# One core: the maximum over partitions of two quantised weights, found by GpSimd instead of two transposes, a row reduction and a matmul

**Trace summary.** One profiled execution on the slowest core, in us unless ns is written; L12 is line 12 of the kernel. 1 busy time (PEld: TensorE's weight loads), 2 busy tenths in 40 slices (PEclk: granted clock), 3 DMA queues, 4 the chain that ended last, 5 costly groups with the idle time before them and its releaser, 6 DMA issues.

```text
span 351.4 us, 14169 instructions
## 1 busy us (share of the span) xinstructions
PE 305.0 (87%) x5246; PEld 258.3 (74%) x5246; DVE 289.8 (82%) x995; ACT 200.0 (57%) x694; POOL 197.0 (56%) x294
## 2 busy tenths in 40 slices
PE   2698778999998998999899989998998998779992
PEld 1687736889887887888798878888887877778232
DVE  4578896688898899889988988897899898895566
ACT  5376552455666665766566666655665666563442
POOL 4002564467766766676676667665766777450013
PEclk9999999999999999999999999998999999999667
DMA  6993000000000000000000000000000000000001
GB/s 201 397 416 145 2 1 3 2 2 3 3 4 3 2 0 0 0 0 0 0 0 0 0 0 0 0 0 0 0 0 0 0 3 3 2 1 2 0 0 62
DMA packets 3219, 11.02 MB, mean 31 GB/s; under 512 B 364, under 2 KB 1268, under 8 KB 2936
## 3 DMA queue, kind: packets, MB, share of 16 engines
q1 hardware_dynamic: 3192, 10.66, 7.9%
HBM read 10.13 MB, written 0.52 MB: 30 GB/s over the span
## 4 chain that ended last, share of the span: by engine, by line
POOL 38%; issue 28%; PE 18%; DVE 10%; ACT 2%; POOLq 1%; DMA 1%; SPq 1%; DVEq 0%; ACTq 0%
POOL silu L1284 19%; POOL hidden_lo L1275 15%; POOL gated L1303 3%; PE p_gu L524 3%; DVE parts L910 2%; PE p_n L603 2%; PE p_rz L480 2%; PE p_ym L587 1%; DVE p_n L900 1%; DMA bias_raw<-biases 1%; PE p_rz L487 1%; DVE ffn_q L1240 1%; DVE addends L904 1%; PE p_rz L595 1%; DVE hidden L961 1%
## 5 line engine op out<-in xcount | busy, mean ns | idle before, releaser
L524 PE MATMUL p_gu<-o_hi,gu_hi 128*128 (+1 forms) x512 | 97.3, 226 | 3.3 <-DVE hidden L961 3.3
L524 PE MATMUL p_gu<-o_hi,gu_lo 128*128 (+1 forms) x512 | 96.8, 225 | 0.0
L524 PE MATMUL p_gu<-o_lo,gu_hi 128*128 (+1 forms) x512 | 96.7, 225 | 0.0
L1284 POOL TENSOR_TENSOR silu<-gate_c,sig 128x512 f32<-128x512 f32 x63 | 81.2, 1288 | 11.3 <-ACT gate_c L791 11.3
L1303 POOL TENSOR_TENSOR gated<-state,gain 128x8 f32<-128x8 f32 x128 | 26.3, 205 | 105.9 <-DVE state L914 105.9
L480 PE MATMUL p_rz<-parts,gru_hi 128*128 128x8 f16 x512 | 46.7, 171 | 23.1 <-DVE parts L910 22.4
L480 PEld LDWEIGHTS p_rz<-parts,gru_hi 128*128 128x128 f16 x512 | 36.0, 98 | 39.4 <-DVE parts L910 33.4
L1275 POOL TENSOR_TENSOR hidden_lo<-hidden,hidden_hi 128x512 f16<-128x512 f32 x55 | 63.9, 1161 | 0.0
L742 ACT ACTIVATE factors<-p_rz 128x32 f32<-128x32 f32 (+1 forms) x133 | 28.3, 213 | 59.5 <-PE p_rz L487 57.1
L524 PEld LDWEIGHTS p_gu<-o_hi,gu_hi 128*128 128x128 f16 x512 | 52.3, 102 | 8.2 <-DVE hidden L961 4.6
L904 DVE TENSOR_TENSOR addends<-z_gate,state 128x16 f32<-128x16 f32 (+1 forms) x133 | 58.3, 438 | 0.0
(11 more groups left out here) (227 smaller groups left out, 912.2 us busy)
## 6 DMA issues: line engine op xcount, KB each, us to landing
gu_f<-gate_up SPq DMA_DIRECT2D x8, 512.0 KB, 14.3
down_f<-down SPq DMA_DIRECT2D x1, 2048.0 KB, 15.9
c_w<-cond_w SPq DMA_DIRECT2D x1, 1024.0 KB, 7.4
gru_f<-gru SPq DMA_DIRECT2D x2, 384.0 KB, 4.2
ffn_sb<-ffn SPq DMA_DIRECT2D x1, 576.0 KB, 9.9
x_tok<-x_tok SPq DMA_DIRECT2D x1, 512.0 KB, 19.7
out<-down_f SPq DMA_DIRECT2D x4, 128.0 KB, 2.0
xT_sb<-xT SPq DMA_DIRECT2D x1, 448.0 KB, 4.7
```

Of the source, the lines that this page charges most:

```text
L524: last = pe.matmul(bank_[:, f * D:(f + 1) * D], (gu_hi, gu_lo, gu_hi)[product][:, e, w], (x_hi, x_hi, x_lo)[product], start=product == 0, ...
L1284: pool.tensor_tensor(silu[:, e % 2, :], gate_c[:, e % 2, :], sig[:, e % 2, :], ALU.mult)\
```

**Timings so far.**

| what | value |
|---|---|
| median of 3 runs | 352.77 us (350.35 to 353.11) |
| the profiled execution: its own time / its span | 353.11 us / 351.4 us |
| mean granted TensorE clock | 0.970 of full speed |
| PE busy | 305.0 us, 87% |
| DVE busy | 289.8 us, 82% |
| ACT busy | 200.0 us, 57% |
| POOL busy | 197.0 us, 56% |
| chain that ended last: POOL / issue / PE / DVE | 38% / 28% / 18% / 10% |

**Task.**

```python
def _quant_per_tensor(x):
    scale = jnp.maximum(jnp.max(jnp.abs(x)), MIN_RANGE) / QP      # one number for the whole tensor
    return (_ste_round(x / scale), scale)

def _qlinear(x2d, w, b):
    xq, sx = _quant_per_tensor(x2d)
    wq, sw = _quant_per_tensor(w)
    out = jnp.matmul(xq, wq.T) + b[None, :]
    return out * (sw * sx)

h = jax.nn.gelu(_qlinear(x.reshape(-1, D), w1, b1), approximate=False)
o = _qlinear(h, w2, b2)
```

**Patch.** The two transposes and the spreading matmul on TensorE go, and so do the row reduction on VectorE and TensorE's extra wait in slot 12. One `partition_all_reduce` of [128, 2] on GpSimd stands in slot 9 of chunk `CHUNKS`, ahead of that slot's `silu`; it writes the maximum over partitions to every partition of `w_amax`. VectorE's remaining steps move to other slots: the two reductions of `ffn_sb` from slots 3 and 5 to 5 and 7, `w_step` and `w_inv` from slot 10 to 11. The two `w_round` and the two `w_q` keep slots 13, 15, 17 and 19.

```diff
-QUANT_DVE = {3: 0, 5: 1, 8: 2, 10: 3, 13: 4, 15: 5, 17: 6, 19: 7}
-QUANT_PE = {7: 0, 9: 1}
+QUANT_DVE = {5: 0, 7: 1, 11: 2, 13: 3, 15: 4, 17: 5, 19: 6}
+QUANT_POOL = 9
...
-            def weight_max(part):
-
-                if part == 0:
-                    pe.wait_ge(wq_dve, 2)
-                    pe.wait_ge(misc_taken, misc_before(CHUNKS) + 2)
-                    pe.transpose(p_misc[0:1, 0:D], w_max[:, 0:1], ident[:, :])
-                    pe.transpose(p_misc[0:1, D:2 * D], w_max[:, 1:2], ident[:, :]).then_inc(wq_pe, 1)
-                else:
-                    pe.wait_ge(wq_dve, 3)
-                    pe.matmul(p_misc[:, 2 * D:2 * D + 2], ones_f[:, :], w_row[:, :], start=True, stop=True)\
-                        .then_inc(wq_pe, 1)
...
                 if s == START + 6 and is_chunk(c - 2):
...
-                    if isinstance(c, int) and c == CHUNKS:
-                        pe.wait_ge(wq_dve, 4)
...
-                if isinstance(c, int) and c == CHUNKS and s in QUANT_PE:
-                    weight_max(QUANT_PE[s])
...
                 elif n == 2:
-                    dve.wait_ge(wq_pe, 1)
-                    dve.tensor_reduce(w_row[:, :], p_misc[0:1, 0:2 * D].rearrange("p (k d) -> p k d", k=2),
-                                      AX_X, ALU.max).then_inc(wq_dve, 1)
-                elif n == 3:
-                    dve.wait_ge(wq_pe, 2)
-                    dve.tensor_scalar(w_step[:, :], p_misc[:, 2 * D:2 * D + 2], MIN_RANGE, 1.0 / QP,
-                                      ALU.max, ALU.mult).then_inc(wq_dve, 1)
+                    dve.wait_ge(wq_pool, 1)
+                    dve.tensor_scalar(w_step[:, :], w_amax[:, :], MIN_RANGE, 1.0 / QP, ALU.max, ALU.mult)\
+                        .then_inc(wq_dve, 1)
+                    dve.wait_ge(wq_dve, 3)
+                    dve.reciprocal(w_inv[:, :], w_step[:, :]).then_inc(wq_dve, 1)
                     dve.wait_ge(wq_dve, 4)
...
+                if isinstance(c, int) and c == CHUNKS and s == QUANT_POOL:
+                    pool.wait_ge(wq_dve, 2)
+                    pool.partition_all_reduce(w_amax[:, :], w_max[:, :], D, bass.bass_isa.ReduceOp.absmax)\
+                        .then_inc(wq_pool, 1)
```

More of the change, by code:

```diff
@@ L273, in build @@
         w_max = sb("w_max", [D, 2])
-        w_row = sb("w_row", [1, 2])
+        w_amax = sb("w_amax", [D, 2])
         w_step = sb("w_step", [D, 2])
@@ L372, in build @@
         wq_dve = sem("wq_dve")
-        wq_pe = sem("wq_pe")
+        wq_pool = sem("wq_pool")
         layer_applied = sem("layer_applied")
@@ L1100, in quant_weights @@
                 elif n == 2:
-                    dve.wait_ge(wq_pe, 1)
-                    dve.tensor_reduce(w_row[:, :], p_misc[0:1, 0:2 * D].rearrange("p (k d) -> p k d", k=2),
-                                      AX_X, ALU.max).then_inc(wq_dve, 1)
-                elif n == 3:
-                    dve.wait_ge(wq_pe, 2)
-                    dve.tensor_scalar(w_step[:, :], p_misc[:, 2 * D:2 * D + 2], MIN_RANGE, 1.0 / QP,
-                                      ALU.max, ALU.mult).then_inc(wq_dve, 1)
+                    dve.wait_ge(wq_pool, 1)
[3 more added lines that the diff above has]
+                    dve.reciprocal(w_inv[:, :], w_step[:, :]).then_inc(wq_dve, 1)
                     dve.wait_ge(wq_dve, 4)
[L1109 to L1112, removed]
+                elif n < 5:
+                    k = n - 3
                     dve.tensor_scalar(w_round[:, k, :], ffn_sb[:, k * F:(k + 1) * F], w_inv[:, k:k + 1], ROUND,
@@ L1115, in quant_weights @@
                 else:
-                    k = n - 6
-                    dve.wait_ge(wq_dve, 6 + k)
+                    k = n - 5
+                    dve.wait_ge(wq_dve, 5 + k)
                     dve.tensor_scalar(w_q[:, k, :], w_round[:, k, :], -ROUND, None, ALU.add).then_inc(wq_dve, 1)
```

**After the run.** Change in run time: +3.3%.

| | before | after |
|---|---|---|
| median of 4 runs | 352.69 us (350.35 to 353.11) | 364.02 us (363.48 to 364.84) |
| span of the profiled execution | 351.4 us | 362.6 us |
| mean granted TensorE clock in it | 0.970 | 0.947 |
| PE / DVE / POOL busy | 305.0 / 289.8 / 197.0 us | 307.2 / 288.3 / 196.9 us |

The change makes the kernel slower, by a ratio of 1.0333 (95% interval 1.0292 to 1.0373), 11.3 us at the medians. No engine is busier by anything like that: GpSimd's busy time did not grow at all. So the time is one of waiting.

The account below looks back on a forecast made before the run. The prediction took the expert loop of waits through POOL's in-order silu as the bound. It summed 352.8 + 6 (all-reduce) - 0.4 (hidden in idle time) + 0.1 to about 358.5 us, range 353.0 to 368.0.

Parts of the forecast that it names:

- Where it strikes: Expert loop at slot 9's silu on POOL: the rest of the all-reduce delays silu, hidden, acc and transpose one for one.
- What is removed: PE's small work in idle time and DVE's 0.40 us row reduction; gain at most about 0.5 us.
- The price of the all-reduce: On POOL ahead of slot 9's silu: four to five passes over 128x512 at 1.28 us, guessed as 6 us.
- The code load: Fetching the all-reduce's code first would add several us ahead of slot 9's silu; given as reason for the high end.
- the case of a fetch: About 6 us for a first call into freshly loaded code, by the Trainium skill; sum then about 364.5 us.
- What the idle time hides: Of POOL's 1.91 us idle before slot 9's silu, some 0.4 us hides the all-reduce; second w_max ends near 298.9 us.
- The way to the other side: All-reduce takes 1 us or less and fits beside gate_c: 352.6 us, the same; no chance of its own given.

**Why the prediction had the direction right and the size wrong.**

The main cause, shown by the runs: the program exchanges GpSimd's loaded code before `partition_all_reduce` and back again before the next silu, a `tensor_tensor`. GpSimd stood still for 5.65 and 7.50 us around an all-reduce of 0.37 us, and the silu of slot 9 came 11.59 us later behind that of slot 7 than before. Exchanging the code by hand around a copy, with no all-reduce at all, cost the same (364.68 us against 351.95 us before on that chip); a copy without the exchange cost nothing that could be measured (351.37 us). That the two kinds of instruction lie in different libraries of code is read from where the sequencer's MODIFY_POOL_CONFIG pairs stand: ahead of the all-reduce and ahead of the next silu, and at neither place with a copy.

- **Where it strikes: right.** The prediction held that the expert loop (silu on GpSimd, hidden on VectorE, TensorE, ScalarE, silu) has no slack and that what delays slot 9's silu is passed on one for one. TensorE waited 11.8 us for hidden, ScalarE's hidden_hi 11.3 us, and behind the silu of slot 9 the span was 52.57 us against 52.11 before: the delay was not made up.
- **What is removed: not contradicted.** At most about 0.5 us was expected from the dropped row reduction and TensorE's dropped work; the sum left it out and added 0.1 us that no row explains. The kernel with a copy in place of the all-reduce measured 0.9978 of the time before (0.9940 to 1.0016): no gain that can be told from none. One trace of each shows the stretch from the silu of slot 9 to the last copy into `x_tok` 1.13 us shorter with the copy (22.37 against 23.50 us).
- **The price of the all-reduce: the step that failed.** The sum had one term of 6 us for "a step that exchanges data between partitions in software", guessed as four to five passes over 128x512. The call takes 0.37 us; a second one behind it began 0.29 us after the first, ran 0.43 us and opened no gap. In that term's place stand two exchanges of code, 13.15 us of idle time. The predicted 358.5 us had the right sign, but for a long call that does not exist.
- **The code load: named, but only once, and left out of the sum.** The prediction put a fetch of the code at "several us more" as a case for the high end. It did not ask what GpSimd's next instruction needs. The way back is the longer half, 7.50 us. A sum with both exchanges and the call would have been 5.65 + 0.37 + 7.50 = 13.5 us, less the 1.9 us that GpSimd idled there before, 11.6 us on 352.8: 364.4 us, against 364.02 measured. This sum is made with hindsight. The prediction also named 364.5 us for the case of a fetch; that this lies near is luck, as it added one fetch of 6 us to a call of 6, and the runs show two exchanges and a call of 0.37.
- **What the idle time hides: too low.** The prediction let it hide 0.4 us, as the second maximum was put at the end of slot 7's work on VectorE, 298.9 us. In the kernel after it stands ahead of that slot's `top_at` and `hidden` and ended at 297.13. The exchange did not even wait for it: its pair stands at 296.5 us, so all of the 1.91 us were hidden. The way to the other side that the prediction named, an all-reduce of 1 us or less that fits beside gate_c, is, as far as the run with the copy can show, what would have happened without the exchanges: the kernel with the copy had 1.05 us to spare at that place.

The Trainium skill, GPSIMD Engine Reference, section "Instruction dispatch", gives approximately 6 us for the first call to a freshly loaded kernel, behind a MODIFY_POOL_CONFIG and "with no visible profile instruction". The first gap agrees in size: 5.65 us in the changed kernel, 5.0 us of it after its input was there. The run with a hand-made load before a plain copy waited 6.25 us too, so here the cost came without a call of the all-reduce, and the way back to `tensor_tensor` cost 6.7 to 7.5 us again.

TensorE's granted clock fell while it had nothing to do: 0.59 over the 7.5 us of the second gap and 0.53 over the 8 us behind it, where it was 1.00 before the change, as these windows of the changed kernel show (busy us of PE, PEld, DVE, ACT, POOL, then PEclk, DMA share, GB/s):

```profile
302.50:310.00 7.50, 0.00 (x0) 0.00 (x0) 0.00 (x0) 0.00 (x0) 0.03 (x1) 0.59 0.00 0
310.00:318.00 8.00, 5.88 (x59) 5.75 (x60) 5.16 (x11) 2.52 (x5) 4.04 (x4) 0.53 0.00 0
318.00:326.00 8.00, 6.76 (x115) 6.24 (x113) 6.79 (x13) 5.03 (x9) 4.20 (x3) 1.00 0.01 2
```

In those 8 us it ran about at the lower of its two levels, 1.2 GHz, and then again at 2.4. What this cost can be bounded by two kernels that differ only in the exchange, the copy with and without the hand-made load. From the silu of slot 9 to the last copy into `x_tok` it was 23.31 us with the load and 22.37 without, 0.94 us more. All of it arose on the way to the second silu behind that of slot 9: 6.48 us at a granted clock of 0.51 against 5.51 us at 1.00. So about 1 us, an estimate from one trace each, comes on top of the gaps. Against the kernel before it hardly shows (0.46 us more in the changed kernel, 0.26 us less with the hand-made load, from the silu of slot 9 to the end), as by the traces about as much was saved there by the moved and dropped steps (23.50 us before, 22.37 with the copy). No run held the clock up, so what the clock alone does in that 1 us stays open.

**What to carry to other kernels.**

Before a GpSimd instruction of another kind goes between the ones in use, look at which code each needs: a rare one cost two exchanges here, gaps of 12.7 to 13.2 us together, for an operand of 128x2, and having used it once bought nothing. Look in the trace for MODIFY_POOL_CONFIG rows of the sequencer and for "issue" gaps behind them, and price the instruction after the new one as well as the new one. If such an instruction is needed, several belong together (the second cost 0.43 us), and in a stretch where GpSimd has that long to idle. The stretch tried, 12.8 us of idle time while the weights came in, was too short: the two gaps took 19.65 us there.

**What the runs showed of the hardware.**

- In slot 9 an exchange of GpSimd's code left gaps of 5.65 to 6.25 us on the way in and 6.74 to 7.50 us on the way back, in four kernels, also where both codes had been loaded before.
- The profile records no DMA packets for it: 3219 packets and 11.02 MB with none, two and four exchanges.
- Early in the launch, with all DMA engines busy (shares 1.01 and 0.99), the gaps were 9.64 and 10.01 us, in one run.
- A pair of MODIFY_POOL_CONFIG did not always cost: the kernel before has one ahead of its first `affine_select`, and GpSimd idled 0.24 us there; why is open. So the sequencer's rows alone are no measure of the time.
- A `partition_all_reduce` of 128x2 in f32 took 0.37 us with its code in place.
